# A four-layer graph network with a 2048-step recurrence: the recurrence written out, and the gates' input sums split over two steps

### What does this kernel compute?

```python
def step(carry, xs):                  # once for each of the 2048 rows
    h, c = carry
    i_t = sigmoid(xi_t + h @ V_i)
    g_t = tanh(xg_t + h @ V_c)
    o_t = sigmoid(xo_t + h @ V_o)
    c_new = h * c + i_t * g_t
    h_new = o_t * tanh(c_new)
    return (h_new, c_new), h_new
```

### What does the change do?

The three loops over blocks become Python loops over t = 0 to 2047, so that the program holds every step, and every wait and column has a constant. `gate_inputs` is cut in two: `gate_biases` writes the bias after step 2, 4 or 6 of a half, and `gate_inputs` adds the product after the step behind it, 3, 5 or 7. Neither is done in the last half block, where nothing uses them. The arithmetic and its order within a sum stay.

```diff
-            def gate_inputs(k, gate, cols):
-
-                into = bank(NGATE * k + gate)[:, 0:HALF]
-                nc.tensor.matmul(into, gate_bias[:, gate, :], ones[0:1, 0:HALF], start=True, stop=False, skip_group_check=True)
-                nc.tensor.matmul(into, U[:, gate, :], FT[:, cols], start=False, stop=False, skip_group_check=True)
+            def gate_biases(k, gate):
+
+                nc.tensor.matmul(bank(NGATE * k + gate)[:, 0:HALF], gate_bias[:, gate, :], ones[0:1, 0:HALF],
+                                 start=True, stop=False, skip_group_check=True)
+
+            def gate_inputs(k, gate, at):
+
+                nc.tensor.matmul(bank(NGATE * k + gate)[:, 0:HALF], U[:, gate, :], FT[:, at:at + HALF],
+                                 start=False, stop=False, skip_group_check=True)
...
-            with pe.Fori(0, N // STEPS) as blk:
-                for u in range(STEPS):
-                    k, col, q = u // HALF, u % HALF, u % 2
-                    t = blk * STEPS + u
+            for t in range(N):
+                    k, col, q = t // HALF % 2, t % HALF, t % 2
...
                     upper(2, 1, 0)
                     lower(2, o_summed)
-                    if col in (2, 4, 6):
-
-                        gate_inputs(1 - k, col // 2 - 1, bass.ds(blk * STEPS + (k + 1) * HALF, HALF))
+                    if t - col + HALF < N and col in (2, 4, 6):
+                        gate_biases(1 - k, col // 2 - 1)
+                    if t - col + HALF < N and col in (3, 5, 7):
+                        gate_inputs(1 - k, col // 2 - 1, t - col + HALF)
...
-            with act.Fori(0, N // STEPS) as blk:
-                for u in range(STEPS):
-                    k, col, q = u // HALF, u % HALF, slice(u % 2, u % 2 + 1)
-                    t = blk * STEPS + u
+            for t in range(N):
+                    k, col, q = t // HALF % 2, t % HALF, slice(t % 2, t % 2 + 1)
...
-                into = HH[:, bass.ds(start + half * HALF, HALF)]
+                into = HH[:, start + half * HALF:start + (half + 1) * HALF]
...
-            with dve.Fori(0, N // STEPS) as blk:
-                for u in range(STEPS):
-                    q, r = slice(u % 2, u % 2 + 1), slice(1 - u % 2, 2 - u % 2)
-                    t = blk * STEPS + u
+            for t in range(N):
+                    u = t % STEPS
+                    q, r = slice(t % 2, t % 2 + 1), slice(1 - t % 2, 2 - t % 2)
...
                     if u % HALF == 4:
-                        keep_half(blk * STEPS, u // HALF)
+                        keep_half(t - u, u // HALF)
```

More of the change, by code:

```diff
@@ L478, in _ @@
             for gate in range(NGATE):
-                gate_inputs(0, gate, slice(0, HALF))
+                gate_biases(0, gate)
+                gate_inputs(0, gate, 0)
             transpose_rows(3, range(2, NCH), b0=6)
@@ L656, in _ @@
                     act.wait_ge(g_summed, t + 1)
-                    nc.scalar.activation(bank(6 + u % 2)[:, 0:1], bank(NGATE * k + 1)[:, col:col + 1], ACT.Tanh).then_inc(g_ready, 1)
+                    nc.scalar.activation(bank(6 + t % 2)[:, 0:1], bank(NGATE * k + 1)[:, col:col + 1], ACT.Tanh).then_inc(g_ready, 1)
                     act.wait_ge(o_summed, t + 1)
@@ L662, in _ @@
                     act.wait_ge(hc_ready, t + 1)
-                    nc.scalar.activation(tanh_c[:, q], bank(6 + u % 2)[:, 0:1], ACT.Tanh,
+                    nc.scalar.activation(tanh_c[:, q], bank(6 + t % 2)[:, 0:1], ACT.Tanh,
                                          bias=hc[:, q], scale=sig_i[:, q]).then_inc(tanh_ready, 1)
```

### What did one profiled run look like?

How to read it: one execution, slowest core, us unless ns; L and a number is a source line. 1 busy time by engine, 2 the same in 40 slices (tenths; PEclk the granted TensorE clock), 3 DMA queues, 4 the chain that set the end, 5 groups by cost and what they waited for, 6 DMA issues and landing times.

```text
span 3296.9 us, 86333 instructions
## 1 busy us (share of the span) xinstructions
PE 1510.9 (46%) x26414; PEld 1141.6 (35%) x26414; DVE 1953.7 (59%) x13086; ACT 1441.9 (44%) x8446; POOL 169.9 (5%) x130
## 2 busy tenths in 40 slices
PE   4989575434343434333443434343434343434343
PEld 4444323333333333333333333333333333333333
DVE  5557896555555555555555555555555555555555
ACT  5331134444444444444444444444444444444444
POOL 0620271000000000000000000000000000000000
PEclk8999885555555555555555555555555555555555
DMA  6010000000000000000000000000000000000000
GB/s 225 1 32 0 0 5 1 2 3 2 3 2 3 2 3 2 3 2 3 2 2 3 2 3 2 3 2 3 2 3 2 3 2 3 2 2 2 3 2 15
DMA packets 13012, 29.04 MB, mean 9 GB/s; under 512 B 1971, under 2 KB 9654, under 8 KB 10422
## 3 DMA queue, kind: packets, MB, share of 16 engines
q1 hardware_dynamic: 10406, 22.02, 1.9%
q10 hardware_dynamic: 2064, 0.55, 0.1%
HBM read 21.52 MB, written 1.05 MB: 7 GB/s over the span
## 4 chain that ended last, share of the span: by engine, by line
ACT 37%; PE 37%; DVE 15%; issue 9%; DMA 1%; SPq 0%; DVEq 0%; POOL 0%; ACTq 0%; POOLq 0%
PE psum L490 21%; ACT work L663 18%; ACT work L659 11%; DVE work L984 11%; ACT work L655 8%; PE psum L412 4%; PE psum L494 3%; PE psum L353 2%; PE psum L474 2%; PE psum L473 2%; PE psum L364 1%; DVE work L898 1%; DVE FT L935 1%; DMA work<-in_adj_dram 1%; PE psum L392 0%
## 5 line engine op out<-in xcount | busy, mean ns | idle before, releaser
L490 PE MATMUL psum<-work,MASK 128*128 128x1 f16 x18432 | 951.5, 168 | 1656.3 <-DVE work L984 1582.5
L490 PEld LDWEIGHTS psum<-work,MASK 128*128 128x128 bf16 x18432 | 802.7, 107 | 1817.5 <-DVE work L984 1741.0
L655 ACT ACTIVATE work<-psum 128x1 f32<-128x1 f32 x2048 | 351.2, 172 | 1471.0 <-PE psum L494 1471.0
L979 DVE TENSOR_SCALAR work<-work 128x1 f32<-128x1 f32 x2048 | 314.6, 154 | 732.1 <-ACT work L659 732.1
L663 ACT ACTIVATE work<-psum,work 128x1 f32<-128x1 f32 x2048 | 720.2, 352 | 0.0
L494 PE MATMUL psum<-work,MASK 128*128 128x1 f16 x6144 | 575.5, 168 | 0.0
L984 DVE CUSTOM_DVE_ANT_0 work<-work 128x1 f16<-128x1 f32 x2048 | 331.5, 162 | 295.3
L494 PEld LDWEIGHTS psum<-work,MASK 128*128 128x128 f16 x6144 | 432.3, 107 | 0.0
L990 DVE SCALAR_TENSOR_TENSOR work<-psum,work 128x1 f32<-128x1 f32 x2048 | 430.7, 210 | 0.0
L659 ACT ACTIVATE work<-psum 128x1 f32<-128x1 f32 x2048 | 414.9, 203 | 20.8 <-PE psum L494 20.8
L987 DVE TENSOR_TENSOR work<-work 128x1 f16<-128x1 f32 x2048 | 332.3, 162 | 72.1
(11 more groups left out here) (132 smaller groups left out, 1005.2 us busy)
## 6 DMA issues: line engine op xcount, KB each, us to landing
work<-in_adj_dram SPq DMA_DIRECT2D x16, 1024.0 KB, 5.3
work<-in_L_ffn_Wd_dram SPq DMA_DIRECT2D x4, 512.0 KB, 6.0
out_dram<-work SPq DMA_DIRECT2D x4, 256.0 KB, 2.4
work<-in_L_ffn_bd_dram SPq DMA_DIRECT2D x1, 512.0 KB, 6.8
W<-in_L_ffn_W_dram ACTq DMA_DIRECT2D x1, 256.0 KB, 2.8
watt<-in_L_gnn_w_att_dram ACTq DMA_DIRECT2D x2, 64.0 KB, 7.2
work<-in_L_gnn_Wq_dram SPq DMA_DIRECT2D x1, 64.0 KB, 8.1
Wfc<-in_L_gnn_W_fc_dram ACTq DMA_DIRECT2D x1, 64.0 KB, 5.8
```

The source lines that it names most:

```text
L490: nc.tensor.matmul(bank(NGATE * k + gate)[:, col:col + 1], Vparts[:, gate, part, :], h1[:, q:q + 1], start=False, stop=False, skip_group_c ...
L655: nc.scalar.activation(sig_i[:, q], bank(NGATE * k)[:, col:col + 1], ACT.Sigmoid).then_inc(i_ready, 1)
L979: v.tensor_scalar(o_scaled[:, q], sig_o[:, q], SCALE_H, None, ALU.mult).then_inc(o_scaled_ready, 1)
```

### How long did it take before?

| | us |
|---|---|
| median of 3 runs | 3307.72 |
| lowest and highest of them | 3303.53 and 3311.19 |
| span of the profiled execution, from its first instruction to its last | 3296.9 |
| time of the profiled execution itself | not given; the span is 10.8 below the median |
| first and last L984 of the recurrence, from the span's start | 529.4 and 3288.5 |

### What happened to the run time?

Faster: a run takes 2.6% less time than it did.

The changed kernel takes 3220.4 us (median of 4 runs, 3215.6 to 3222.0) against 3305.7 for the kernel before (median of 4, beside it): a ratio of 0.974, 95% interval 0.9726 to 0.9754. The forecast was 3219.

The account below looks back on a forecast made before the run. The bound was a ring of dependent steps over TensorE, ScalarE and VectorE, 1.296 us each, 2047 in a row. Gains of 63.8 + 22.5 + 2.5 = 89 us off the median 3307.7 gave 3219 us, range 3199 to 3244.

Parts of the forecast that it names:

- Jump and second gap: At each block's end TensorE lacks instructions, and one step later ScalarE waits for it; straight code removes both, gaining 63.8 us.
- Gate inputs: Bias and product together made 96 steps of the recurrence 0.234 us late; split over two steps they fit, gaining 22.5 us.
- Registers: Constants replace register waits, additions for t and computed columns in every step; no gain per step, 10 us either way.
- VectorE's crossings: Stalls where VectorE passes to its next code packet: half of 112 exposed at 0.32 us, 18 us against 20.5 before.
- ScalarE's, 0: ScalarE's passing from one code packet to the next was taken to cost nothing, at most 26 us.
- From the span to the time: The profiled span, 3296.9 us, lay 10.8 under the median 3307.7; the 89 us were taken off the median.
- A plain step other than 1.296 us: Sign of being wrong: a recurrence step away from block ends no longer takes 1.296 us.
- the rest over 2047 x 1.296 us: Sign of being right: 10 to 25 us beyond plain steps, made of stalls near 0.3 us over several VectorE lines.
- crossings that never show: Rival, chance 0.13: straight code streams and all VectorE packet stalls end; gain 106.8 us, time 3201 us.
- late gate steps: Rival, chance 0.07: bias and product each still delay the next step by 0.234 us, 186 late steps, 3262 us.
- a straight code that arrives too late: Rival, chance 0.04: TensorE's never-repeated code pages each arrive late, up to 345 us, 3560 in all.
- code that comes out not as written: Rival, chance 0.01: loops kept or the steps grown, time within 0.2% of before.

### Why was the prediction right?

**Jump and second gap, 63.8 us.** Right. The distances of L984s give 41.8 + 22.1 = 63.9 for the profile of before, and nothing of either in the one after; three jumps instead of fifteen left 12.7, a fifth as they should. The prediction's 43 for the jump was 1.2 too much and its 20.8 for the second gap, read from a wait, 1.3 too little. That the three engines jump behind the same gap was argued; TensorE alone written out shows it: 22 us instead of the whole.

**Gate inputs, 22.5 us.** Right: 22 us in the traces and 20 in the times, both for the split alone and for straight code without it. Bias and product each fit into a step without making it longer.

**Registers, nothing.** Right as far as it can be seen: looped and straight kernels share the same plain steps, 1.294 to 1.300 us.

**VectorE's crossings, 18 us, ScalarE's, 0.** Right in the sum, 19.1 us, and that with some luck, as the parts lean against each other. VectorE showed 65 of its 112 crossings and not 56, but at 0.25 us on average and not 0.32, so 16.4 us; ScalarE showed 16 of its 80, 14 of them in steps of their own with 2.6 us. Of the seven places I had three exposed, two with slack and two free: it is so, but L988 costs 0.23 and L991 0.07. That the stalls are crossings was a reading of sixteen steps and 128 instructions. It is shown now: by the one remainder of all 65, by the stalls moving to the counted instruction when one or two were added, and by the packets on the queue. Of the Trainium skill's rule that a boundary crossing is mostly hidden ("Runtime: NRT & Kernel Launch", "Instruction fetch mechanics"), this trace shows 47 of 112 hidden on VectorE; TensorE's packets, 205 in the run, left no stall at all in the recurrence.

**From the span to the time.** Here two errors met, and that 3219 came so near to 3220.4 is luck in part. I took the 10.8 us between span and median for something that lies around the span; in the runs that give both numbers it is 1.7 (3300.3 and 3298.6, 3222.0 and 3220.3). So the execution profiled before had taken some 3298.6, 9 us less than the median, and 89 us off that would have been 3210. The other way, the plain step that I held at 1.296 was 1.300 in the execution profiled after: 8.2 us over 2047 steps. The spans differ by 76.6: 106.2 - 18.9 = 87.3 of stalls gone, less 8.2 for the step and 2.6 for a later start of the recurrence (532.0 against 529.4). The medians differ by 85.3, nearer to the 89, as neither hangs on one execution. The 3.7 us that the gain fell short were half made up by the kernel before, whose median was 3305.7 this time and not 3307.7.

By their letter, two of the prediction's signs spoke against it. A plain step other than 1.296 us was to be a sign of being wrong, and it was 1.300; but the looped kernels were seen from 1.294 to 1.300 too, so the change didn't make it. And the rest over 2047 x 1.296 us was 27.1 us, above the 10 to 25 foretold, of which 8.2 are that step and 18.9 the stalls.

The rivals: crossings that never show were refuted by the table of late instructions, late gate steps by the 1.30 us of theirs, a straight code that arrives too late by a chain of waits without a gap, and code that comes out not as written by the packets, 202 on q14 in place of 294.

### What carries over to other kernels?

In a loop whose body is a chain of short dependent steps, subtract the plain step from every turn and sort the rest by place in the body: what comes once per block is the jump, what comes at fixed steps is extra work, what comes at a fixed distance in instructions is a crossing from one packet of code to the next. Where all engines of the chain jump at the same time, one loop written out alone leaves most of the gap: here 39.7 of 41.8 us. Ask which engine comes back last, and write out its loop with the others. The number of instructions per step and their offset decide where crossings fall. Where the chain leaves an engine slack at some instruction and none at another, padding that costs nothing can be worth more than an instruction saved.

### What did the runs show of the hardware that was not expected?

- A wait that becomes an instruction of its own costs 0.10 us on VectorE and 0.08 on ScalarE when it holds the condition that comes last: on VectorE the operation behind it starts 0.14 us after the event instead of 0.04.
